# V, Q and K products accumulated term by term instead of slice by slice

## The diff under test

`product` did, for each row block and each contraction slice, the three terms in turn. `product_by_terms` does one term for all slices and, for V, for both row blocks, then the next term; V, Q and K of all heads go through it, with the same products on the same operands. For V only the first product of the bank carries `start`. In head 0 each term waits for just its own operands (`w_hi`, `w_split`, `ln_hi`, `ln_lo`), and the order of the last two terms differs by step. The three `FILL` products before the first V go, the first QK stands before the third `L` on TensorE, ScalarE handles V(0,1) before the third `L`, and VectorE normalises the fourth pair of row blocks before it makes V(0,0)'s `lo`.

```diff
--- before.py
+++ after.py
@@ -46,10 +46,10 @@
 WARM_UP = 12
 
 PE_BEFORE = [
-    ("FILL", 0, 2), ("L", 0, 0), ("L", 1, 0), ("FILL", 1, 3), ("V", 0, 0), ("V", 0, 1), ("L", 2, 0), ("QK", 0, 0), ("L", 3, 0),
-    ("V", 0, 2), ("QK", 0, 1), ("QK", 0, 2), ("S", 0, 0), ("S", 0, 1), ("V", 0, 3), ("S", 0, 2), ("S", 0, 3), ("QK", 1, 0),
-    ("QK", 1, 1), ("V", 1, 0), ("V", 1, 1), ("S", 1, 0), ("QK", 1, 2), ("S", 1, 1), ("V", 1, 2), ("S", 1, 2), ("S", 1, 3),
-    ("QK", 2, 0), ("QK", 2, 1), ("V", 1, 3), ("QK", 2, 2),
+    ("FILL", 0, 2), ("L", 0, 0), ("L", 1, 0), ("V", 0, 0), ("V", 0, 1), ("QK", 0, 0), ("L", 2, 0), ("L", 3, 0), ("V", 0, 2),
+    ("QK", 0, 1), ("QK", 0, 2), ("S", 0, 0), ("S", 0, 1), ("V", 0, 3), ("S", 0, 2), ("S", 0, 3), ("QK", 1, 0), ("QK", 1, 1),
+    ("V", 1, 0), ("V", 1, 1), ("S", 1, 0), ("QK", 1, 2), ("S", 1, 1), ("V", 1, 2), ("S", 1, 2), ("S", 1, 3), ("QK", 2, 0),
+    ("QK", 2, 1), ("V", 1, 3), ("QK", 2, 2),
 ]
 PE_HEAD = [
     ("S", 0, 0), ("S", 0, 1), ("AV", -2, 0), ("AV", -2, 1), ("S", 0, 2), ("S", 0, 3), ("AV", -2, 2), ("AV", -2, 3), ("V", 0, 0),
@@ -65,7 +65,7 @@
     ("DN", 1, 1), ("DN", 1, 2), ("DN", 1, 3), ("DN", 1, 4), ("DN", 1, 5),
 ]
 ACT_BEFORE = [
-    ("W", 0, 0), ("L", 0, 0), ("W", 0, 1), ("L", 1, 0), ("V", 0, 0), ("L", 2, 0), ("V", 0, 1), ("L", 3, 0), ("QK", 0, 0),
+    ("W", 0, 0), ("L", 0, 0), ("W", 0, 1), ("L", 1, 0), ("V", 0, 0), ("V", 0, 1), ("L", 2, 0), ("L", 3, 0), ("QK", 0, 0),
     ("V", 0, 2), ("QK", 0, 1), ("QK", 0, 2), ("S", 0, 0), ("W", 0, 2), ("S", 0, 1), ("S", 0, 2), ("W", 0, 3), ("V", 0, 3),
     ("S", 0, 3), ("QK", 1, 0), ("QK", 1, 1), ("W", 0, 4), ("V", 1, 0), ("V", 1, 1), ("QK", 1, 2), ("W", 0, 5), ("S", 1, 0),
     ("S", 1, 1), ("W", 1, 4), ("V", 1, 2), ("S", 1, 2), ("PH", 0, 0), ("QK", 2, 0), ("S", 1, 3), ("PH", 0, 1), ("QK", 2, 1),
@@ -85,7 +85,7 @@
 ]
 DVE_BEFORE = [
     ("N", 0, 0), ("N", 1, 0), ("NA", 0, 0), ("NA", 1, 0), ("L", 0, 0), ("N", 2, 0), ("L", 1, 0), ("N", 3, 0), ("NA", 2, 0),
-    ("V", 0, 0), ("NA", 3, 0), ("L", 2, 0), ("V", 0, 1), ("L", 3, 0), ("QK", 0, 0), ("V", 0, 2), ("QK", 0, 1), ("S", 0, 0),
+    ("NA", 3, 0), ("V", 0, 0), ("L", 2, 0), ("V", 0, 1), ("L", 3, 0), ("QK", 0, 0), ("V", 0, 2), ("QK", 0, 1), ("S", 0, 0),
     ("QK", 0, 2), ("S", 0, 1), ("TR", 0, 0), ("S", 0, 2), ("TR", 0, 1), ("S", 0, 3), ("TR", 0, 2), ("V", 0, 3), ("TR", 0, 3),
     ("QK", 1, 0), ("QK", 1, 1), ("S", 1, 0), ("R", 0, 0), ("V", 1, 0), ("V", 1, 1), ("QK", 1, 2), ("S", 1, 1), ("TR", 1, 0),
     ("S", 1, 2), ("TR", 1, 1), ("S", 1, 3), ("V", 1, 2), ("TR", 1, 2), ("QK", 2, 0), ("TR", 1, 3), ("R", 1, 0), ("QK", 2, 1),
@@ -795,6 +795,17 @@
                 return last
 
 
+            def product_by_terms(dsts, pairs, terms):
+
+                for n, (a_part, b_part, waits) in enumerate(terms):
+                    for s, count in waits:
+                        pe.wait_ge(s, count)
+                    for d, (dst, todo) in enumerate(zip(dsts, pairs)):
+                        for t, (a, b) in enumerate(todo):
+                            last = te.matmul(dst, a(a_part), b(b_part), start=(n, d, t) == (0, 0, 0),
+                                             stop=n == len(terms) - 1 and t == DT - 1, skip_group_check=True)
+                return last
+
             pe.wait_ge(const_made, 4)
             for _ in range(WARM_UP):
                 last = te.matmul(z_bank[:, 0:P], ident[:, :], ident[:, :], start=True, stop=True)
@@ -816,27 +827,35 @@
                     for _ in range(i):
                         te.matmul(pj_ring[-1][:, 0:P], ident[:, :], ident[:, :], start=True, stop=True)
                 elif kind == "QK":
-                    if h == 0 and i < 2:
-                        pe.wait_ge(ln_lo, XN // 2 if i == 0 else XN)
-
+                    pairs = [(lambda n, t=t: w_qk[h % HG, n][:, 0 if i == 1 else 1, t, :], lambda n, t=t: qk_rows(n, t, i))
+                             for t in range(DT)]
                     pj_free(pe, kind, h, i)
+                    if h == 0:
+
+                        n = W_AT["qk_0", 0] + 1
+                        terms = {0: [("hi", "hi", [(w_hi, n), (ln_hi, XN // 2)]), ("hi", "lo", [(ln_lo, XN // 2)]),
+                                     ("lo", "hi", [(w_split, n)])],
+                                 1: [("hi", "hi", [(ln_hi, XN)]), ("lo", "hi", []), ("hi", "lo", [(ln_lo, XN)])],
+                                 2: [("hi", "hi", []), ("hi", "lo", []), ("lo", "hi", [])]}[i]
+                        product_by_terms([pj_bank(kind, h, i)[:, :]], [pairs], terms).then_inc(pj_done, 1)
+                        continue
                     if i == 0:
                         pe.wait_ge(w_split, W_AT[f"qk_{h % HG}", h // HG] + 1)
-                    product(pj_bank(kind, h, i)[:, :], [(lambda n, t=t: w_qk[h % HG, n][:, 0 if i == 1 else 1, t, :],
-                                                         lambda n, t=t: qk_rows(n, t, i)) for t in range(DT)]).then_inc(pj_done, 1)
+                    product_by_terms([pj_bank(kind, h, i)[:, :]], [pairs], [("hi", "hi", []), ("hi", "lo", []), ("lo", "hi", [])]).then_inc(pj_done, 1)
                 elif kind == "V":
+                    pj_free(pe, kind, h, i)
+                    dsts = [pj_bank(kind, h, i)[:, b * GW:(b + 1) * GW] for b in range(2)]
+                    pairs = [[(lambda n, t=t, kb=kb: xT[n][:, t, kb * P:(kb + 1) * P], lambda n, t=t: w_v[h % 2, n][:, t, :])
+                              for t in range(DT)] for kb in (2 * i, 2 * i + 1)]
                     if h == 0:
-                        pe.wait_ge(ln_lo, i + 1)
-
-                    pj_free(pe, kind, h, i)
+
+                        n = W_AT["v", 0] + 1
+                        terms = [("hi", "hi", [(w_hi, n), (ln_hi, i + 1)]), ("lo", "hi", [(ln_lo, i + 1)]), ("hi", "lo", [(w_split, n)])]
+                        product_by_terms(dsts, pairs, terms if i == 0 else [terms[0], terms[2], terms[1]]).then_inc(pj_done, 1)
+                        continue
                     if i == 0:
                         pe.wait_ge(w_split, W_AT["v", h] + 1)
-                    for b in range(2):
-                        kb = 2 * i + b
-                        last = product(pj_bank(kind, h, i)[:, b * GW:(b + 1) * GW],
-                                       [(lambda n, t=t: xT[n][:, t, kb * P:(kb + 1) * P], lambda n, t=t: w_v[h % 2, n][:, t, :])
-                                        for t in range(DT)])
-                    last.then_inc(pj_done, 1)
+                    product_by_terms(dsts, pairs, [("hi", "hi", []), ("hi", "lo", []), ("lo", "hi", [])]).then_inc(pj_done, 1)
                 elif kind == "S":
 
                     if i in (0, 2):
```

## The computation

```python
# x (4, 1024, 256), W_K, W_Q, W_V (16, 128, 256), W_O (256, 2048), w1, w2 (704, 256), w3 (256, 704)
n = layernorm(x)
k, q, v = (einsum('ihd,bpd->biph', W, n) for W in (W_K, W_Q, W_V))
scores = einsum('biph,biqh->biqp', k, q)
masked = scores * mask - 1e10 * (1 - mask)              # causal
z = einsum('biqp,biph->biqh', softmax(masked / sqrt(128)), v)
x = x + einsum('df,bqf->bqd', W_O, heads_joined(z))
n = layernorm(x)
hidden = sigmoid(n @ quantize(w1).T) * (n @ quantize(w2).T)
x = x + hidden @ quantize(w3).T
```

## Where the time went without the edit

| | before |
|---|---|
| time, median of 2 runs | 291.48 us (291.28 to 291.67) |
| profiled execution | 291.74 us, span 290.0 us |
| spans of the 8 cores | 289.0 to 290.0 us, granted clock 0.997 to 1.0 |
| PE busy | 281.9 us (97%), 1776 products |
| weight loads (PEld) | 255.1 us, 1776 |
| DVE, ACT, POOL busy | 217.6, 186.1, 186.3 us |
| chain that ended last | PE 89%, DVE 4%, ACT 3%, POOL 2% |

### One profiled run, no edit

The page is one execution under the profiler, slowest core; times in us unless marked ns, Lnnn a source line. Parts: engine busy times, 40 slices in busy tenths (PEclk is TensorE's granted clock), DMA queues, the critical chain, the costliest instruction groups (busy, mean ns, idle before and its releaser), DMA issues.

```text
span 290.0 us, 5275 instructions; the slowest of 8 cores (289.0 to 290.0 us)
## 1 busy us (share of the span) xinstructions
PE 281.9 (97%) x1776; PEld 255.1 (88%) x1776; DVE 217.6 (75%) x445; ACT 186.1 (64%) x363; POOL 186.3 (64%) x155
## 2 busy tenths in 40 slices
PE   7899999999999999999999999999999999999995
PEld 7787988888988898999989898999898999899994
DVE  4768788787776878686878777877878686576874
ACT  2356597959685666766766767666665756684552
POOL 3603758592919789796969696979889735481200
PEclk9999999999999999999999999999999999999999
DMA  7861565885955445566655354755252513300002
GB/s 157 209 187 37 160 131 140 151 219 123 243 146 124 94 104 133 126 130 147 147 156 127 95 131 94 210 154 134 70 130 69 134 47 94 90 2 1 0 2 72
DMA packets 19658, 34.23 MB, mean 118 GB/s; under 512 B 4592, under 2 KB 6640, under 8 KB 19632
## 3 DMA queue, kind: packets, MB, share of 16 engines
q1 hardware_dynamic: 19248, 32.92, 46.6%
q0 software_dynamic: 384, 0.98, 1.4%
HBM read 13.70 MB, written 0.52 MB: 49 GB/s over the span
## 4 chain that ended last, share of the span: by engine, by line
PE 89%; DVE 4%; ACT 3%; POOL 2%; issue 1%; POOLq 0%; ACTq 0%; DVEq 0%
PE pj L794 42%; PE scores L794 18%; PE z_bank L908 16%; PE scores L940 4%; PE pj L950 2%; PE z_bank L800 2%; PE scores L876 1%; PE z_bank L893 1%; DVE scores L728 1%; DVE probs L737 1%; PE pj L861 1%; ACT probsT_hi L636 1%; PE scores L813 1%; ACT k_hi L603 1%; POOL probsT_lo L543 1%
## 5 line engine op out<-in xcount | busy, mean ns | idle before, releaser
L543 POOL TENSOR_TENSOR probsT_lo<-arena,probsT_hi 128x1024 fp32r<-128x1024 f32 (+3 forms) x60 | 92.4, 1572 | 54.3 <-ACT probsT_hi L636 54.3
L625 ACT ACTIVATE probs<-scores,neg_max 128x256 f32<-128x256 f32 (+3 forms) x60 | 47.8, 796 | 29.1 <-DVE neg_max L728 29.0
L728 DVE CUSTOM_DVE_ANT_0 scores<-scores,hidden_keys 128x256 f32<-128x256 f32 (+1 forms) x64 | 52.6, 824 | 14.6 <-PE scores L794 14.5
L737 DVE STREAM_TRANSPOSE probs<-probs 128x256 f32<-128x256 f32 (+3 forms) x60 | 50.5, 842 | 12.5 <-ACT probs L625 12.4
L636 ACT ACTIVATE probsT_hi<-arena 128x1024 fp32r<-128x1024 f32 (+3 forms) x60 | 42.5, 735 | 0.0
L611 ACT ACTIVATE v_hi<-pj 128x512 fp32r<-128x512 f32 x32 | 19.2, 599 | 29.9 <-PE pj L794 29.9
L794 PE MATMUL pj<-xT_hi,w_qk_hi 128*128 128x512 f32 x96 | 38.0, 396 | 0.1
L794 PE MATMUL pj<-xT_lo,w_qk_hi 128*128 128x512 f32 x96 | 37.7, 393 | 0.0
L794 PE MATMUL pj<-w_v_hi,xT_hi 128*128 128x256 f32 x128 | 36.6, 286 | 0.9 <-POOL w_v_lo L507 0.3
L794 PE MATMUL pj<-xT_hi,w_qk_lo 128*128 128x512 f32 x96 | 37.4, 389 | 0.0
L794 PE MATMUL pj<-w_v_hi,xT_lo 128*128 128x256 f32 x128 | 36.1, 282 | 0.0
(11 more groups left out here) (112 smaller groups left out, 696.2 us busy)
## 6 DMA issues: line engine op xcount, KB each, us to landing
arena<-probs SPq DMA_DIRECT2D x228, 80.0 KB, 2.1
raw_qkv<-wqkv SPq DMA_DIRECT2D x24, 256.0 KB, 3.9
raw_ff<-w SPq DMA_DIRECT2D x3, 704.0 KB, 8.3
raw_o<-wo SPq DMA_DIRECT2D x8, 256.0 KB, 3.6
raw_ff<-w SPq DMA_DIRECT2D x2, 640.0 KB, 6.7
arena<-xk SPq DMA_DIRECT2D x4, 256.0 KB, 4.9
arena<-probs POOLq DMA_DIRECT2D x12, 80.0 KB, 3.0
stream<-xq SPq DMA_DIRECT2D x1, 512.0 KB, 6.4
```

The source lines that it names most:

```text
L543: gp.tensor_tensor(turned_probs("lo", r), cells_of(turned[h % 2], r), turned_probs("hi", r).bitcast(f32), ALU.subtract).then_inc(pl_done, 1)
L625: sc.activation(cells_of(probs[h % 2][:, :], i), by_cell(src), ACT.Exp, bias=neg_max[:, h, i:i + 1], scale=-1.0, accum_out=row).then_inc(s ...
L728: ve.tensor_tensor_reduce(out=tile, in0=tile, in1=hidden_keys[:, S - keys_of(i):], scale=1.0, scalar=LARGEST, op0=ALU.add, op1=ALU.min, ac ...
L737: ve.transpose(own, own).then_inc(tr_done, 1)
```

## A guess before measuring

TensorE was taken to bound the cycle after head 0. Reordering counted zero; of about 0.7 us gained at the first scores, about 0.6 us was to reach the end: 291.48 - 0.6 = 290.9 us, range 290.1 to 292.0.

## Timing with the edit

New time over old: 0.9977, so close to no change.

The kernel after takes 290.88 us (median of 17 runs, 290.75 to 291.10), the kernel before 291.58 us in the same comparison (16 runs, 291.27 to 292.11). The ratio is 0.9977, interval 0.9970 to 0.9985: 0.70 us or 0.23% faster. It lies inside the predicted range of 290.1 to 292.0, beside the predicted 290.9. Runs in which a die was granted a lower clock are left out of every ratio and every median, which leaves two runs of twelve for the step lists alone, and eight to eleven for each of the other experiments.

The account below looks back on a forecast made before the run.

Parts of the forecast that it names:

- Order in the cycle: Steady cycle of all heads: reordering the 672 V, Q and K products costs zero, uncertain by a few ns each.
- The rival named there: All 672 products: three different weights in turn cost 4 ns more each, adding 2.7 us, 293.6 us; no separate chance given.
- The first V starts and ends 0.9 us earlier: Head 0: hi by hi starts when transposes end at 9.20 us, without awaiting the weights' lo part; about 0.9 us earlier.
- First scores 0.7 us earlier: Head 0: fourth transposes follow an earlier normalisation, so the first scores, at 20.91 us before, come about 0.7 us earlier.
- a normalisation moved forward by 0.3 us: Head 0, VectorE: the normalisation that ended at 15.27 us comes about 0.3 us earlier, and the fourth transposes follow it.
- A part of the lead lost in heads 0 to 2: Waits of heads 0 to 2, one for GpSimd 0.5 us, can take part of the lead; about 0.6 us reaches the end.

## Looking back

### Why the prediction was right, and which step missed

**The main cause.** The kernel became 0.70 us faster (291.58 to 290.88 us, ratio 0.9977, 0.9970 to 0.9985) because head 0's first scores start 0.77 us earlier, 11.01 us behind the second transposes for 11.78 (medians over eight cores), and from there to the feed-forward layer both kernels take the same time, 247.75 and 247.76 us; from that layer to the end it is 21.33 and 21.28 us. With head 0 changed and all other heads in their old order the ratio was 0.9983 (0.9974 to 0.9992), so the gain is made in head 0. Inside head 0 it takes two parts together: the waits by term (each term of a product waits for its own operands only) and the new lists of steps (above all the first QK ahead of the third transposes). With the waits by term and the old lists of steps the kernel was 0.9995 of before with the fillers and 0.9991 without them; with the new lists and the old waits it was 1.0016, by two runs. Together they are 0.9977. None of the three parts is clear of no change by its time; what tells them apart is the distance to the first scores, 11.65, 11.53 and 12.48 us, for 11.78 before and 11.01 with both. The waits by term free TensorE early, and a QK that stands ahead of the third transposes gives it something to do: with the QK behind them TensorE was idle for 1.08 us on core 0, because the rows to turn were not normalised before 13.1 us. With the QK ahead but the first V still at its old time, the third transposes came late and a later V was idle for 0.91 us.

**Order in the cycle: no effect. Right.** The prediction took the reordering of the 672 products as zero, since TensorE was busy for 40.00 of 40.00 us and each product had its own load of the operand that TensorE holds in place (its weights, whatever the tensor is) already. The order alone, with the old waits and lists, had a ratio of 1.0007 (0.9998 to 1.0015), and its cycle stretch took 247.74 us. The rival named there, 4 ns for each product and 293.6 us, is excluded: nearly all of its 2.7 us would have stood in that stretch, whose medians in all eight traces lie within 0.03 us of each other. The trace shows why two equal weights in a row were worth nothing: every product loads its weights, repeated or not (1776 loads for 1776 products before, 1770 for 1770 after), and the load, 0.19 us, overlaps with the products ahead. The Trainium skill, "TensorE: Matmul & The Clock Gate", section "Step-by-step: what each phase is for", says that the next weights are loaded while the present product runs. The trace agrees: 256-column products start 0.12 us apart either way, which is less than the load takes.

**The first V starts and ends 0.9 us earlier: right in kind, the start mis-sized.** It starts 1.23 us earlier (0.41 us behind the start of the second transposes for 1.64, medians). The prediction let it start when the transposes' rows end, 9.20 us, but a product starts while the modelled end of the one ahead is still to come. The first V then waits inside itself: on core 0 its terms start at 9.01, 9.57 and 10.16 us, the last two 0.05 us behind the lo part they need, so it takes 1.73 us, and 1.52 us where the three fillers are put back and start it later. The lead at its end is close to the 0.9 us that was named: the next V started 2.14 us behind the second transposes for 3.15 in the median, 1.00 us earlier.

**First scores 0.7 us earlier: 0.77 us, right as far as the fourth transposes, behind them with luck.** The fourth transposes were said to be bound by a normalisation moved forward by 0.3 us, and to gain besides what stood between the two before. The normalisation ends 5.85 us behind the second transposes' start for 6.25 in the median, 0.39 us earlier, and the transposes wait for it in the kernel after (0.34 us of idle time on core 0), as said. They start 0.78 us earlier in the median and 0.93 on core 0, since before they stood behind QK(0,0) and not behind the normalisation.

From the fourth transposes to the first scores it is 5.09 us on core 0 in both kernels, which the prediction took for granted; two differences that it did not have cancel. One is a loss: VectorE's step for V(0,0)'s lo part now stands behind the normalisation, it frees the bank that the third V of head 0 needs only at 15.04 us, and that V starts 0.60 us behind the fourth transposes for 0.35 before. The other is a gain: before, the product for Q waited for the lo part of the last turned rows and started 1.66 us behind that V, now it begins with the hi part, 1.53 us behind it, and from there to the scores it is 2.96 us for 3.08. With the waits by term and the old lists only the gain is left, and the distance from the fourth transposes to the scores was 4.84 us. The prediction also read its times from core 1, where the scores stood 12.37 us behind the second transposes, farther than on any other core; there they came 1.36 us earlier, so the 0.7 us holds for the median and not for the core that was read.

**A part of the lead lost in heads 0 to 2: wrong.** The prediction subtracted about 0.1 us for waits there and forecast 0.6 us at the end. Nothing was lost: the stretch that holds all those waits, the 0.5 us for GpSimd among them, took the same time to 0.01 us. The likely reason, which no run here tried by itself, is that they are waits for work that TensorE's own results started, so they move with it. The term should have been zero, and the forecast the 0.7 us of the first scores. The times alone could not tell: the measured gain of 0.70 us has an interval of 0.44 to 0.87 us, which holds both.

**The fillers.** Their removal was thought of as part of the gain only through the earlier V. Put back into the changed kernel they moved the first V by 0.67 us, the first QK by 0.46 and the first scores by 0.28, and the kernel took 0.9976 of before (0.9967 to 0.9986), not to be told from the change without them. The granted clock was 1.00 over the first 22 us of both the kernel before, with them, and the kernel after, without (core 0).

**What stays open.** The three moved steps (QK on TensorE, V(0,1)'s rounding on ScalarE, a normalisation on VectorE) were put back together; how much each is worth alone was not tried. The VectorE one has a gain, the normalisation 0.3 us earlier, and a price, the third V 0.25 us later behind the fourth transposes, and whether another place for V(0,0)'s lo part would keep the gain without the price was not tried either.

### What to carry to other kernels

When a product of several terms waits for its slowest operand, order it by terms and let each term wait for its own operand: the new order cost nothing in the steady state here (ratio 1.0007, 0.9998 to 1.0015). Then look at what stands next in that engine's queue, since the time gained is kept only if the next step is one that can run; here the waits alone brought 0.26 us at most and the new lists alone a loss of about 0.5 us, neither clear of noise, and both together 0.70 us. The lead won at the start of this kernel, which one engine bounds, arrived whole at its end, also through waits of that engine: compare the time between two fixed points behind the change to see it, rather than the noisier totals.

### What was not expected of the hardware

The lead depends on when the first inputs land. In the trace of the change three cores of eight (4, 5 and 6) had their first scores 11.4 to 12.0 us behind the second transposes, the other five 10.99 to 11.01. The timeline of ScalarE on core 4 after:

```profile
7.82 0.63 ACT L595 ACTIVATE w_v_hi<-raw_qkv 128x512 fp32r<-128x512 f32 x1 [5.81 <-DMA raw_qkv<-wqkv]
8.36 0.58 ACT L598 ACTIVATE xT_hi<-z_bank 128x512 fp32r<-128x512 f32 x1
```

V's weights landed at 7.80 us there, against 7.0 us on core 0, and since ScalarE rounds the weights ahead of xT, TensorE's first V started 1.15 us behind the second transposes instead of 0.41. On cores 5 and 6 it was the other input: the first transposes began only 0.59 and 0.44 us ahead of the second (1.09 us on core 0), so their rounding was not done when the second ended. In the trace of the kernel with head 0 alone changed three cores had such close transposes (0.48 to 0.71 us) and a fourth had V's weights as late as 7.8 us, and its median distance was 11.40 us. Before, the first V waited for the weights' lo part on every core (1.63 to 1.65 us behind the second transposes), and this did not show. The time of the kernel is that of the slowest core, which was core 4 in this trace, so a late transfer on one of eight cores can cost part of the gain.

A wait inside a product had a price where it was met only just before. On core 0 after, the last term of the first V, started 0.05 us behind the weights' lo part, took 0.58 us to the next start; in the trace with the fillers back its operand had long been there, and the same four products took 0.48 us.
